# A recurrent two-layer model with routed feed-forward blocks: layer-norm statistics moved from the vector engine to the scalar engine's accumulated sums

### What does this kernel compute?

```python
x = L0_attn_hidden_states                       # (8, 1024, 128)
xn = _layernorm(x, axis=-1)
s = _L0_attn_ref(xn, ...)                       # convolution, SiLU, recurrence, gate, projection
g = _silu(_L0_ffn_ref(xn, ...))                 # top 4 of 16 small experts
x = x + s * g
xn = _layernorm(x, axis=-1)
s = _L1_attn_ref(xn, ...)                       # the same kind, with a second layer norm of its own
g = _silu(_L1_ffn_ref(xn, ...))                 # top 1 of 8 experts, 512 wide
x = x + s * g

def _layernorm(x, axis=-1, eps=1e-05):
    m = jnp.mean(x, axis=axis, keepdims=True)
    v = jnp.var(x, axis=axis, keepdims=True)
    return (x - m) / jnp.sqrt(v + eps)

# in both recurrences, for each token:
    dA = jnp.exp(dt_t[:, :, None] * A[None])
    h = h * dA + dt_t[:, :, None] * B_t[:, None, :] * x_t[:, :, None]
    y = jnp.einsum('bin,bn->bi', h, C_t)
# second layer, after the recurrence (rows of 256):
    out = ssm_out * gate
    mu = jnp.mean(out, axis=-1, keepdims=True)
    var = jnp.mean(jnp.square(out - mu), axis=-1, keepdims=True)
    out = (out - mu) * lax.rsqrt(var + 1e-05) * ln_g + ln_b
# second layer, for each expert e:
    h = jax.nn.relu(jnp.einsum('bsd,df->bsf', x, w1[e]) + b1[e])
    y = jnp.einsum('bsf,fd->bsd', h, w2[e]) + b2[e]
```

### What was edited?

DVE's statistics instructions (bn_stats, bn_aggr, the addition of epsilon, the product of mean and scale) go. ACT takes the mean by a Copy with an accumulated sum and the sum of squares by a Square with the mean as bias, for every tile of 128 tokens, in both normalisations; epsilon is the bias of the logarithm. POOL forms the product of mean and scale, in unit 29; ACT's normalising pass goes from unit 29 to units 30 and 31, one half each, and PE waits for each half by itself. In the second layer, more pieces of units 15 and 22 stand behind the B matmul in PE's list, and in these units the pieces of front and back go ahead of the expert block. The expert block's output bias is no longer a fifth PE matmul (one row of ones by the bias row); POOL adds it to the stored block, and the transfers of the block and of the next expert's weights wait for that. The next rows' transfer goes ahead of them.

```diff
-        AFTER_B = [{13, 15, 17, 19, 21, 23, 25}, {3, 8, 14, 16}]
-        BLOCKS_AFTER_B = {14, 20, 21}
+        AFTER_B = [{13, 15, 17, 19, 21, 23, 25}, {3, 8, 14, 15, 16, 22}]
+        BLOCKS_AFTER_B = {14, 15, 20, 21}
...
-        def sp_load_block(sp, B, s, par, i):
+        def sp_load_rows(sp, B, s, par, i):
             j = i % 2
-
             if i == 0:
                 sp.wait_ge(scattered, 16 * TILES * (s + 1))
             sp.dma_start(block_x[j][:, :], T[f"sorted_x{par}"][i * P:(i + 1) * P, :]).then_inc(block_in[j], 16)
+
+        def sp_load_expert(sp, B, s, par, i):
+            j = i % 2
             e = sp.value_load(block_expert[par][0:1, i:i + 1], min_val=0, max_val=E1 - 1)
             sp.dma_start(expert[j][:, :], T["experts"][bass.ds(e, 1)].rearrange("a p n -> p (a n)"))\
                 .then_inc(expert_in[j], 16)
 
         def sp_blocks(sp, B, s, par, k):
             i = k // 2
+            if k % 2 == 0 and 1 <= i and i + 1 < BLOCKS:
+                taken(sp, B, f"YT{i}")
+                sp_load_rows(sp, B, s, par, i + 1)
+            if k == 0:
+                sp_load_rows(sp, B, s, par, 1)
             if k % 2 == 0 and 1 <= i <= BLOCKS:
-                taken(sp, B, f"YT{i}")
+                sp.wait_ge(bias_added, BLOCKS * s + i)
                 sp.dma_start(T[f"sorted_y{par}"][(i - 1) * P:i * P, :], block_y[(i - 1) % 2][:, :])\
                     .then_inc(block_out[(i - 1) % 2], 16)
             if k % 2 == 0 and i + 1 < BLOCKS:
-                sp_load_block(sp, B, s, par, i + 1)
+                sp_load_expert(sp, B, s, par, i + 1)
...
-                        pe.matmul(bank[:, 0:DM], hidden[n % 2][:, m * P:(m + 1) * P],
-                                  expert[n % 2][:, FF + m * DM:FF + (m + 1) * DM], start=(m == 0), stop=False)
-                    mm = pe.matmul(bank[:, 0:DM], ones_row[:, :], expert[n % 2][0:1, 2 * FF + FB:2 * FF + FB + DM],
-                                   start=False, stop=True)
+                        mm = pe.matmul(bank[:, 0:DM], hidden[n % 2][:, m * P:(m + 1) * P],
+                                  expert[n % 2][:, FF + m * DM:FF + (m + 1) * DM], start=(m == 0), stop=(m == FB - 1))
...
+        def pool_blocks(pool, B, s, k):
+            i = k // 2
+            if k % 2 == 0 and 1 <= i <= BLOCKS:
+                n = (i - 1) % 2
+                taken(pool, B, f"YT{i}")
+                pool.tensor_tensor(block_y[n][:, :], block_y[n][:, :], expert[n][:, 2 * FF + FB:2 * FF + FB + DM], ALU.add)\
+                    .then_inc(bias_added, 1)
...
-        E_LOAD, E_STATS, E_RSTD, E_NORM = 25, 27, 28, 29
+        E_LOAD, E_MEAN, E_RSTD, E_SHIFT, E_NORM = 25, 27, 28, 29, (30, 31)
...
-                if n == 0:
-                    pe.wait_ge(xn_ready, g + 1)
+                pe.wait_ge(xn_ready, 2 * g + 1 + n)
...
         def act_norm(act, layer, s, g, k):
+            if k == E_MEAN:
+                act.wait_ge(x_in, 16 * (g + 1))
+                for j in range(TILES):
+                    i = act.activation(scrap[:, j * DM:(j + 1) * DM], x_tok[:, j, :], ACT.Copy, scale=-1.0 / DM, accum_out=minus_mean[:, j:j + 1])
+                i.then_inc(mean_ready, 1)
             if k == E_RSTD:
-
-                act.wait_ge(ln_step, 3 * g + 2)
-                act.activation(rstd[:, :], rstd[:, :], ACT.Ln).then_inc(rstd_ready, 1)
+                act.wait_ge(mean_ready, g + 1)
+                for j in range(TILES):
+                    i = act.activation(scrap[:, j * DM:(j + 1) * DM], x_tok[:, j, :], ACT.Square, bias=minus_mean[:, j:j + 1],
+                                       accum_out=squares[:, j:j + 1])
+                i.then_inc(squares_ready, 1)
+                act.wait_ge(squares_ready, g + 1)
+                act.activation(rstd[:, :], squares[:, :], ACT.Ln, bias=eps[:, 0:1], scale=1.0 / DM).then_inc(rstd_ready, 1)
                 act.wait_ge(rstd_ready, 2 * g + 1)
                 act.activation(rstd[:, :], rstd[:, :], ACT.Exp, scale=-0.5).then_inc(rstd_ready, 1)
-            if k == E_NORM:
-                act.wait_ge(ln_step, 3 * g + 3)
-                if layer == 1:
-                    at_least(act, scattered, 16 * TILES * s)
-                for j in range(TILES):
+            if k in E_NORM:
+                n = E_NORM.index(k)
+                if n == 0:
+                    act.wait_ge(nmr_ready, g + 1)
+                    if layer == 1:
+                        at_least(act, scattered, 16 * TILES * s)
+                for j in range(4 * n, 4 * n + 4):
                     i = act.activation(xn[:, j, :], x_tok[:, j, :], ACT.Identity, bias=nmr[:, j:j + 1], scale=rstd[:, j:j + 1])
                 i.then_inc(xn_ready, 1)
+
+        def pool_norm(pool, g, k):
+            if k == E_SHIFT:
+                pool.wait_ge(rstd_ready, 2 * g + 2)
+                at_least(pool, xn_ready, 2 * g)
+                pool.tensor_tensor(nmr[:, :], minus_mean[:, :], rstd[:, :], ALU.mult).then_inc(nmr_ready, 1)
...
-        def dve_norm(dve, g, k):
-            if k == E_STATS:
-                dve.wait_ge(x_in, 16 * (g + 1))
-                for j in range(TILES):
-                    i = dve.bn_stats(stats[:, j, :], x_tok[:, j, :])
-                i.then_inc(ln_step, 1)
-                wait_apart(dve, ln_step, 3 * g + 1)
-                for j in range(TILES):
-                    i = dve.bn_aggr(mv[:, j, :], stats[:, j, :])
-                i.then_inc(ln_extra, 1)
-                dve.wait_ge(ln_extra, g + 1)
-                dve.tensor_scalar(rstd[:, :], mv[:, :, 1], EPS, None, ALU.add).then_inc(ln_step, 1)
-            if k == E_RSTD:
-                dve.wait_ge(rstd_ready, 2 * g + 2)
-                dve.scalar_tensor_tensor(nmr[:, :], mv[:, :, 0], -1.0, rstd[:, :], ALU.mult, ALU.mult).then_inc(ln_step, 1)
...
-            if layer == 1 and k == 2:
-                dve.wait_ge(y_taken, 2 * g + 2)
-                for j in range(TILES):
-                    i = dve.bn_stats(out_stats[:, j, :], zs[p][:, j, :])
-                i.then_inc(back_sum, 1)
-                wait_apart(dve, back_sum, s + 1)
-                for j in range(TILES):
-                    i = dve.bn_aggr(out_mv[:, j, :], out_stats[:, j, :])
-                i.then_inc(back_step1, 1)
-                dve.wait_ge(back_step1, 3 * s + 1)
-                dve.tensor_scalar(out_r[:, :], out_mv[:, :, 1], EPS, None, ALU.add).then_inc(back_step1, 1)
...
-            if layer == 1 and k == 4:
-                act.wait_ge(back_step1, 3 * s + 2)
-                act.activation(out_r[:, :], out_r[:, :], ACT.Ln).then_inc(back_act, 1)
+            if layer == 1 and k in (3, 4):
+                if k == 3:
+                    act.wait_ge(y_taken, 2 * g + 2)
+                else:
+                    act.wait_ge(out_mean_ready, 2 * s + 1)
+                for j in range(4 * (k - 3), 4 * (k - 3) + 4):
+                    i = act.activation(scrap[:, j % 4 * CH * P:(j % 4 + 1) * CH * P], zs[p][:, j, :], ACT.Copy, scale=-1.0 / (CH * P), accum_out=out_mean[:, j:j + 1])
+                i.then_inc(out_mean_ready, 1)
+            if layer == 1 and k in (5, 6):
+                if k == 5:
+                    act.wait_ge(out_mean_ready, 2 * s + 2)
+                else:
+                    act.wait_ge(out_squares_ready, 2 * s + 1)
+                for j in range(4 * (k - 5), 4 * (k - 5) + 4):
+                    i = act.activation(scrap[:, j % 4 * CH * P:(j % 4 + 1) * CH * P], zs[p][:, j, :], ACT.Square, bias=out_mean[:, j:j + 1], accum_out=out_squares[:, j:j + 1])
+                i.then_inc(out_squares_ready, 1)
+            if layer == 1 and k == 7:
+                act.wait_ge(out_squares_ready, 2 * s + 2)
+                act.activation(out_r[:, :], out_squares[:, :], ACT.Ln, bias=eps[:, 0:1], scale=1.0 / (CH * P)).then_inc(back_act, 1)
                 act.wait_ge(back_act, 2 * s + 1)
                 act.activation(out_r[:, :], out_r[:, :], ACT.Exp, scale=-0.5).then_inc(back_act, 1)
...
                     pe_b(pe, g, k, like % 2)
+                    if late:
+                        pe_side(pe, g, like, k)
                     if layer_at(like) == 1 and k in BLOCKS_AFTER_B:
                         pe_blocks(pe, (g, like), g - SEQS, k)
-                    if late:
...
+                    if layer_at(like) == 1:
+                        pool_blocks(pool, (g, like), g - SEQS, k)
```

More of the change, by code:

```diff
@@ L85, in build @@
         diag_d = sb("diag_d", [P, CH, P])
-        ones_row = sb("ones_row", [1, P])
         out_w = [sb(f"out_w{l}", [P, CH, DM]) for l in range(2)]
@@ L112, in build @@
         g_tok = [sb(f"g_tok{q}", [P, TILES, DM]) for q in range(2)]
-        stats = sb("stats", [P, TILES, 6])
-        mv = sb("mv", [P, TILES, 2])
+        scrap = sb("scrap", [P, LEN], BF16)
+        eps = sb("eps", [P, 1])
+        minus_mean = sb("minus_mean", [P, TILES])
+        squares = sb("squares", [P, TILES])
         rstd = sb("rstd", [P, TILES])
@@ L168, in build @@
```

(36 more changed lines are left out.)

### What does the profiler show before the change?

One profiled execution on the slowest core, in us unless ns is written; L12 is line 12 of the kernel. 1 busy time (PEld: TensorE's weight loads), 2 busy tenths in 40 slices (PEclk: granted clock), 3 DMA queues, 4 the chain that ended last, 5 costly groups with the idle time before them and its releaser, 6 DMA issues.

```text
span 2478.9 us, 33920 instructions
## 1 busy us (share of the span) xinstructions
PE 1983.5 (80%) x10936; PEld 1438.4 (58%) x10936; DVE 2249.2 (91%) x2395; ACT 1388.4 (56%) x2258; POOL 1567.6 (63%) x740
## 2 busy tenths in 40 slices
PE   6787868878787878868698896978979879698685
PEld 3455646555554656555466665656756666576574
DVE  3599999999999999999989989999899898988996
ACT  3555555646555555636457475574755746657452
POOL 0356656666666666667666676766667676666755
PEclk9897989989797989889699897998879989789787
DMA  1333434434333434433466665665556656556573
GB/s 42 110 133 118 149 121 142 138 114 146 128 137 119 145 121 143 138 126 134 152 201 196 195 202 188 195 202 190 194 174 198 210 177 199 179 191 209 180 239 119
DMA packets 189110, 396.16 MB, mean 160 GB/s; under 512 B 20800, under 2 KB 105088, under 8 KB 188928
## 3 DMA queue, kind: packets, MB, share of 16 engines
q1 hardware_dynamic: 182880, 384.63, 47.8%
q0 software_dynamic: 4096, 8.40, 1.1%
q10 hardware_dynamic: 1952, 0.87, 0.1%
HBM read 370.36 MB, written 23.46 MB: 159 GB/s over the span
## 4 chain that ended last, share of the span: by engine, by line
issue 30%; POOL 26%; PE 21%; DVE 17%; DMA 2%; ACT 2%; POOLq 1%; DVEq 0%; SPq 0%; ACTq 0%
POOL weighted L950 19%; DVE hs L943 6%; DVE b_ps L935 5%; PE y_ps L902 4%; PE side_ps L493 4%; PE b_ps L884 2%; POOL g_tok L438 2%; DMA block_x<-sorted_x 2%; POOL sp_t L966 2%; PE side_ps L380 1%; POOL sorted_x L433 1%; PE side_ps L390 1%; PE side_ps L546 1%; PE side_ps L500 1%; PE side_ps L525 1%
## 5 line engine op out<-in xcount | busy, mean ns | idle before, releaser
L950 POOL TENSOR_TENSOR weighted<-hs,c_sb 128x1024 f32<-128x1024 f32 x512 | 1222.0, 2389 | 780.9 <-DVE hs L943 771.2
L943 DVE TENSOR_TENSOR_SCAN hs<-decay,b_ps 128x1024 f32<-128x1024 f32 x512 | 1168.4, 2282 | 33.6 <-POOL weighted L950 13.7
L935 DVE TENSOR_TENSOR b_ps<-u,b_ps 128x1024 f32<-128x1024 f32 x512 | 619.7, 1210 | 102.2 <-PE b_ps L884 94.4
L918 ACT ACTIVATE decay<-dt,A 128x1024 f32<-128x1024 f32 x512 | 585.3, 1146 | 76.8 <-DVE hs L943 76.3
L902 PE MATMUL y_ps<-ident,weighted 128*128 128x128 f32 x4096 | 620.4, 302 | 7.2 <-POOL weighted L950 7.2
L902 PEld LDWEIGHTS y_ps<-ident,weighted 128*128 128x128 f32 x4096 | 553.7, 158 | 99.4 <-issue 33.9
L884 PE MATMUL b_ps<-parts,spread 96*128 96x512 bf16 x1024 | 344.5, 421 | 225.0 <-DVE hs L943 224.9
L884 PEld LDWEIGHTS b_ps<-parts,spread 96*128 96x128 bf16 x1024 | 88.6, 104 | 372.9 <-DVE hs L943 263.0
L493 PE MATMUL side_ps<-xnT,conv_mm 128*128 128x512 f32 x512 | 243.4, 620 | 1.6 <-ACT xl L588 0.8
L588 ACT ACTIVATE xl<-side_ps,conv_b 128x512 f32<-128x512 f32 x64 | 44.0, 688 | 211.7 <-PE side_ps L493 211.7
L493 PEld LDWEIGHTS side_ps<-xnT,conv_mm 128*128 128x128 f32 x512 | 96.9, 199 | 105.9 <-issue 100.6
(11 more groups left out here) (168 smaller groups left out, 2745.4 us busy)
## 6 DMA issues: line engine op xcount, KB each, us to landing
c_sb<-c_rows SPq DMA_DIRECT2D x512, 512.0 KB, 3.8
expert<-in_experts SPq DMA_DIRECT2D x120, 578.0 KB, 4.7
block_x<-sorted_x SPq DMA_DIRECT2D x120, 64.0 KB, 3.5
sorted_y<-block_y SPq DMA_DIRECT2D x120, 64.0 KB, 3.6
x_tok<-in_x SPq DMA_DIRECT2D x8, 512.0 KB, 4.5
x_back<-in_x SPq DMA_DIRECT2D x8, 512.0 KB, 5.8
x<-x_back SPq DMA_DIRECT2D x8, 512.0 KB, 3.4
x_tok<-x SPq DMA_DIRECT2D x8, 512.0 KB, 5.6
```

The costliest lines, as they stand in the source:

```text
L918: act.activation(decay[ka % 4][:, :], dt[p if own else 1 - p][:, c, :], ACT.Exp, scale=A[layer][:, c, n:n + 1]).then_inc(decay_ready, 1)
L935: dve.tensor_tensor(b_ps[k % 2][:, :], u[:, c, :], b_ps[k % 2][:, :], ALU.mult).then_inc(inject_ready, 1)
L943: dve.tensor_tensor_scan(hs[k % 2][:, :], decay[k % 4][:, :], b_ps[k % 2][:, :], 0.0, ALU.mult, ALU.add)\
L950: pool.tensor_tensor(weighted[k % 4][:, :], hs[k % 2][:, :], c_sb[k % 4][:, :], ALU.mult)\
```

### What were the times without the change?

| | before |
|---|---|
| time, median of 3 runs (lowest to highest) | 2486.25 us (2480.49 to 2496.74) |
| profiled execution: its time, its span | 2480.78 us, 2478.9 us |
| DVE busy | 2249.2 us, 91% |
| PE busy | 1983.5 us, 80% |
| POOL busy | 1567.6 us, 63% |
| ACT busy | 1388.4 us, 56% |
| granted PE clock, mean | 0.868 of full speed |
| DVE scans, 512 | 1168.4 us |
| DVE multiplications by u into PSUM, 512 | 619.7 us |

### What was expected?

The prediction took DVE to bound the kernel, busy for 2249.2 of 2478.9 us. Its sum was 2486 - 90 (DVE) + 25 (ACT) - 15 (wait for the B matmul) = 2406 us, range 2365 to 2450 us.

### Did it help?

The edit saved 0.63% of the run time.

The changed kernel takes 2468.43 us (median of 8 runs, 2466.13 to 2471.33) against 2484.98 us before in the same comparison: a ratio of 0.9937, 95% interval 0.9918 to 0.9956. It is faster, by some 16.5 us and not by the 80 us that were forecast. Its profiled execution has a span of 2464.3 us.

The account below looks back on a forecast made before the run.

Parts of the forecast that it names:

- Most of this lies on the path: DVE's removed statistics groups run back to back, mostly without a wait, so most of their estimated 90 us shortens the kernel.
- The term of 90 us for DVE: Statistics removed from DVE: four largest groups 76.8 us, with smaller ones an estimated 90 us, about two thirds concerning the second layer.
- ACT's load, put at 25 us: Added ACT passes, 140 to 185 us, crowd second-layer units 3 to 6 and 27 to 28, eating some 25 us.
- into its idle time: POOL's 120 bias additions, each an eighth of 2378 ns, 36 us in all, fit where POOL is idle.
- strongest way to a slower kernel: Second layer: late ACT delays expert block, B matmul and POOL's addition; DVE stalls 14 us a sequence; about 2510 us; slower 0.07.
- The order of the second layer, put at 15 us: PE loses 35 us of matmuls and more pieces stand behind the B matmul: 15 us off DVE's 69.7 us wait.

### Why was the prediction wrong?

The prediction, 2406 us (2365 to 2450 us), had the direction right and the size wrong: 2468.43 us were measured. DVE's idle time grew by 76 of the 90.7 us that its busy time lost. The prediction's sum took 90 us off for DVE, put 25 us on for ACT, took 15 us off for the order of the second layer, and had no term for POOL's waits. Measured are 26 us less for moving the statistics from DVE to ACT, in place of 65, and 26 us more for the bias on POOL, in place of nothing.

**The main cause.** The change made two chains of other engines longer by where it put the work in the in-order lists of POOL and ACT, and DVE, with less of its own to do, waited for their ends. (1) The normalised rows came too late: the product of mean and scale stood on POOL behind a 2.36 us softplus addition, and the normalising pass was moved a unit later, so the transposes that stand ahead of the B matmul in PE's list held that matmul back. With the product at the head of that unit's list and the pass one unit earlier, and all else as changed, the kernel took 2444.97 us, 23 us less. (2) The expert block's bias stood on POOL, where it waited for ACT's copy of the block, with the weighting of the states and the transfers of the block and of the next weights behind it; with the bias back on PE, and all else as changed, the kernel took 2442.26 us, 26 us less. Both together were not tried.

**"Most of this lies on the path": the step that failed.** The term of 90 us for DVE was right as busy time (90.7 us). As time of the kernel, with ACT's passes paid for, it was worth 26 us: the changed kernel takes 2468.43 us, and the same kernel with the statistics back on DVE 2494.56 us. That the groups had run without waiting showed that DVE was the last to arrive at those places, but not by how much. In the first layer unit 28 lost 3.4 us, and units 29, 1, 2 and 3 gained 0.9, 0.7, 1.7 and 0.2 us: 139.7 us a pair became 139.9. The 0.9 us in unit 29 come from a chain that the statistics had covered: POOL's weighting and softplus addition and ACT's exponential end up to 1.3 us after DVE has nothing else to do, in this wait of the changed kernel (120 to 1250 us), which with the statistics back on DVE is gone there:

```profile
DVE sum_tok L840 <- ACT xn L649: 10.5, 8, 1.3
```

The 2.3 us of units 1 and 2 were made by the late rows; with the rows earlier they went away, and a pair took 137.3 us.

**ACT's load, put at 25 us.** Its amount was right: 143 us, where 140 to 185 were estimated. Its price and its place were not. With seven eighths of the first sums and three quarters of the second left out, the kernel took 2456.63 us, 12 us less. In its profile the time before the first scan is 8 us shorter and that after the last 5 us, and the pairs between them are 5 us longer in all; the crowded units of the second layer, where the prediction had put the loss (3 to 6, 27 and 28), kept their lengths within 0.3 us. At the start the changed kernel is nevertheless ahead of the kernel before (its first scan ends at 99.3 us, not 103.3); at the end it lost 6 us (35.6 us behind the last scan, not 29.4), which shows in DVE's wait for the last output projection, before and after (from 2449 us and from 2428 us on):

```profile
DVE sum_tok L1033 <- PE side_ps L996: 10.4, 2, 8.2
```

```profile
DVE sum_tok L1036 <- PE side_ps L1010: 20.3, 2, 16.5
```

**POOL's additions "into its idle time".** They take 64.0 us, not 36, but their length is the smaller part of it. POOL waited a further 65.0 us at them, nearly all for ACT, and in some 25 us of that the scan of the states that it was to weight next had already ended. The prediction named this chain as its strongest way to a slower kernel and gave it no term in its sum. (The 2510 us that it put on that way do not follow from its own sum: 14 us in each of eight sequences, on top of 2406 us, are 2518 us.) The bias costs the 26 us above. It is not cured by putting the addition behind the weighting: that took 2465.28 us, since the wait for POOL at DVE's multiplication (24.0 to 0.4 us) turned into one for PE's B matmul (39.5 to 68.5 us). There PE waited 58.5 us for the next expert's weights (2.4 us in the changed kernel), whose transfer waits for the addition.

**The order of the second layer, put at 15 us.** The wait for the B matmul did fall, from 69.7 to 39.5 us, and units 16 and 23 lost 2.4 and 3.3 us; unit 24, behind them, is 2.9 us longer, and with the bias back on PE still 2.0 us longer than before. With the statistics on DVE, order and bias together made the kernel 9.5 us slower than before (2494.56 against 2485.03 us). If the bias is worth the 26 us that it cost in the changed kernel, the order alone gains about 16 us, near to the forecast; this is worked out from two kernels and was not timed by itself.

### What carries over to other kernels?

Work taken off the busiest engine is worth no more than the distance to the chain that ends next at that place: read for each stage when the other engines' results for the following step were ready, and do not add up busy time over the program. Before a small operation goes to an engine with room, look at what stands ahead of it and behind it in that engine's list: here a product of 0.2 us behind an addition of 2.4 us, and an addition of 0.5 us that waits for a third engine and holds up both ready work and transfers, cost over 20 us each. An extra pass on a half-idle engine cost nothing that showed in this running pipeline, and some us at the start and at the end, where less runs beside it.

### What did the runs show of the hardware?

A DVE copy of 8 elements a partition took 0.17 us before and up to 3.15 us in the changed kernel. Where it overlapped a product of POOL, its record ended 0.03 to 0.04 us after that product's; so in all six such cases of the changed kernel, and before the change the small addition of epsilon to the variances (8 elements a partition) did nearly the same in 14 of 16 cases (1.3 us each, ending 0.02 to 0.03 us after POOL's instruction). The cases that overlapped nothing on POOL took 0.17 to 0.18 us. One case in the changed kernel's timeline, DVE first, then POOL:

```profile
1699.31 3.07 DVE L775 COPY wanted<-top 128x8 f32<-128x8 f32 x1
1699.39 2.99 DVE L957 TENSOR_TENSOR_SCAN hs<-decay,b_ps 128x1024 f32<-128x1024 f32 x1
```

```profile
1699.99 2.35 POOL L964 TENSOR_TENSOR weighted<-hs,c_sb 128x1024 f32<-128x1024 f32 x1
```

The copy ends at 1702.38 us and the product at 1702.34 us. The next scan's record runs beside the copy and is 2.99 us long where the mean is 2.29, so this hold costs the recurrence about 0.7 us and not the 3 us of the copy. Of the six cases three are like this; in the other three, with copies of 2.1 to 2.6 us, the scan's record starts only when the copy is over, and the hold costs 2.0 to 2.4 us. The Trainium skill, page "SBUF — State Buffer", section "Who interferes with whom", says that DVE in its two-port modes, which copies and scalar operations can enter, contends with GpSimd for a shared pair of ports that whoever issues first holds for the whole instruction; by the same section a DVE instruction with two inputs in SBUF contends with a GpSimd instruction that reads SBUF. The ends of these copies agree with that, and so does the one maximum of two SBUF operands that took 2.7 us. That the order of issue decides does not show here: in the case above the copy's record starts 0.68 us before the product's and still ends with it. The scans, with one operand in SBUF, kept their mean of 2.28 to 2.29 us beside POOL in both kernels.

A summed pass on ACT is followed by a read of the accumulator of 0.19 to 0.21 us, but the records overlap: in a row of them a copy of 128 columns and its read (301 and 193 ns) follow the last ones after 0.29 us, a square and its read (388 and 188 ns) after 0.38 us. From the start of one read to the start of the next pass 0.09 us go by, so the 384 reads cost ACT an estimated 35 us and not the 76 us that their lengths add up to.
